# A fused layernorm, Mamba block and gated FFN: layernorm sums from added tiles, no zero products, a scan that begins with one channel pair

## The diff under test

- Chunk 0 is loaded in 8 tiles; DVE adds them as they land, and one product with ones gives the mean. Chunk 1 is added on DVE too (values and squares), one product each. For chunks 2 and 3 four DMAs of GpSimd, three of them adding, sum pairs of tiles into the two tiles of `xin`, and PE makes two products where it made eight.
- Chunk 0 is normalised tile by tile, and PE's first product waits for each tile in turn.
- The products with zeros that opened and closed each `p_ssm` group are gone; the first and last `ssm` product carry the flags.
- The weights of `ssm` for chunk 0 are loaded at once, and some weight loads stand in another order.
- Only `dt` tiles 0 and 1 are made ahead of the scan; 2 and 3 are made inside step (0, 0), where the `g` tiles 2 and 3 are now evicted too. The second `dt` tile of a later pair is ended on DVE, and stored, one step later, between the two halves of the first unit's scan.
- In step 0 of the odd halves and of half 7, the `out` products follow the `f` products.

```diff
-        return f[:n] + out + f[n:] if turns else f + out
+        return f[:n] + out + f[n:] if turns and (half, i) != (1, 0) else f + out
...
-    return f[:turns[0]] + out + f[turns[0]:] if turns else f + out
+    return f[:turns[0]] + out + f[turns[0]:] if turns and i > 0 else f + out
...
+def late_dt_job(h, i):
+    return dt_job(*step_before(h, i)) if (h, i) != (0, 0) else None
...  SyncE
-            x_chunk(0)
-            x_chunk(1)
-            sp.dma_start(pre_wssm, w_ssm[0:8]...)
-            for ch in range(DT):
+            for k in range(HT):
+                sp.dma_start(xn[0][:, k], xT[k, :, toks(0)]).then_inc(x0_in[k], 16)
+            for ch in range(NW):
                 weight(("x", ch), w_x[ch])
-                if ch == 9:
-                    sp.wait_ge(wssm_used, 8)
-                    sp.dma_start(pre_wssm, w_ssm[8:16]...)
-            for j in range(PRE_J):
-                dt_weights(0, j)
-                for k in range(2):
-                    weight(("g", 2 * j + k), w_g[2 * j + k])
+            sp.dma_start(pre_wssm, w_ssm...)
+            sp.dma_start(xn[1][:, :, :], xT[:, :, toks(1)]...)
+            for ch in range(NW, DT):
+                weight(("x", ch), w_x[ch])
+            dt_weights(0, 0)
+            for ch in range(2 * PRE_J):
+                weight(("g", ch), w_g[ch])
+            dt_weights(0, 1)
+            for kind, k in step_tiles(0, 0)[0:2]:
+                weight((0, 0, kind, k), tile_source(0, 0, kind, k))
...  TensorE
-            mean_sum(0, ...); square_sum(0, ...); mean_sum(1, ...)
-            pe.wait_ge(xn_ready, 1)
-            ssm_open(0)
+            warm_up()                  # 4 products with zeros into p_ssm
+            mean_sum(0); square_sum(0)
             for j in range(NI):
                 ...
+                if j == 2:
+                    mean_sum(1)
+                if j == 4:
+                    square_sum(1)
-            square_sum(1, ...)
-            ssm_products(0, NI - 1)
-            ssm_close(0)
             bank_product(("g", 0), xn[0])
-            ssm_square_means(0)
-            bank_product(("g", 1), xn[0])
-            dt_product(0, 0, 0)
-            dt_product(0, 0, 1)
-            bank_product(("g", 2), xn[0])
+            bank_product(("g", 1), xn[0], {4: lambda: ssm_products(0, NI - 1), 6: lambda: ssm_square_means(0)})
+            bank_product(("g", 2), xn[0], {5: lambda: [dt_product(0, 0, k) for k in range(2)]})
...
-                if more and half == 0:
-                    ssm_open(c + 1)
...  mean_sum for chunks 2 and 3
+                    pe.wait_ge(sum_in, 16 * 4 * (e - 1))
+                    pe.wait_ge(srs_full, e)
+                    for k in range(2):
+                        mm = pe.matmul(p_ssm[:, :], lhsT=col(C_ONES, 0, P), rhs=xin[:, k, 0:TC], ...)
...  ScalarE, step (0, 0), after decays(U0, 3)
+                        for k in range(2):
+                            gate_tile(0, 1, k, ("g", 2 + k))
+                        gate_store(0, 1, [("g", 2), ("g", 3)])
+                        dt_tile(0, 1, 1)
...  VectorE
                     scan_first(U0)
+                    if (h, i) == (0, 0):
+                        dt_tile(0, 1, 0)
+                    if late_dt_job(h, i):
+                        dt_tile(*late_dt_job(h, i), 1)
                     scan_rest(U0)
...
                     scan_rest(U1)
-                    if dt_job(h, i):
-                        dt_tile(*dt_job(h, i), 1)
...  GpSimd, chunks 2 and 3
+                    if half == 1 and c + 2 < NCH and 1 <= i <= 4:
+                        add_x(c + 2, i - 1)
```

More of the change, by code:

```diff
@@ L239, in build @@
         p_st = [ps("p_st0"), ps("p_st1")]
-        pre_wssm = hid[:, :, :].rearrange("p k t -> p (k t)")[:, 0:8 * SROWS].rearrange("p (n m) -> p n m", m=SROWS)
+        pre_wssm = hid[:, :, :].rearrange("p k t -> p (k t)")[:, 0:DT * SROWS].rearrange("p (n m) -> p n m", m=SROWS)
+        x_sum = [hid[:, 7], hid[:, 4]]
+        first_sq = [*(hid[:, 3 + k] for k in range(5)), *(dtb[:, k] for k in range(3))]
         ln_sq = [xin[:, 0, 0:TC], xin[:, 1, 0:TC]]
@@ L331, in staged_before, with squares_before, square_products_before @@
             return 1 + max(n for key, n in G_NO.items() if key[0] < h)
+        def squares_before(e):
+            return (0, HT, HT + 2, 2 * HT + 2, 3 * HT + 2)[e]
+        def square_products_before(e):
+            return (0, HT, HT + 1, 2 * HT + 1, 3 * HT + 1)[e]
         def combine_job(h, i):
@@ L356, in dt_weights, with tile_source @@
                     sp.dma_start(wdt[:, k], w_dt[2 * j + k]).then_inc(wdt_full[k], 16)
-            def x_chunk(e):
-                sp.dma_start(xn[e % 2][:, :, :], xT[:, :, toks(e)].rearrange("k p t -> p k t")).then_inc(x_in[e % 2], 16)
+            def tile_source(h, i, kind, k):
+                if kind == "x":
+                    return w_x[2 * i + k]
+                if kind == "g":
+                    return w_g[2 * gate_job(h, i)[1] + k]
+                if kind == "f":
+                    return (w_1 if first_layer(k) else w_2)[k % CHUNK_F // 16 * GRP + k % 8]
+                return w_o[2 * i + k]
             def scan_unit(U):
@@ L372, in scan_unit @@
                 sp.dma_start(unit[:, U % NU], spill[ch, :, :, half_toks(h)]).then_inc(unit_in[U % NU], 16)
-            sp.dma_start(par[:, :], params).then_inc(params_in, 16)
-            x_chunk(0)
-            x_chunk(1)
-            sp.dma_start(pre_wssm, w_ssm[0:8].rearrange("n p m -> p n m")).then_inc(pre_wssm_full, 16)
-            for ch in range(DT):
-                weight(("x", ch), w_x[ch])
-                if ch == 9:
-                    sp.wait_ge(wssm_used, 8)
-                    sp.dma_start(pre_wssm, w_ssm[8:16].rearrange("n p m -> p n m")).then_inc(pre_wssm_full, 16)
-            for j in range(PRE_J):
-                dt_weights(0, j)
-                for k in range(2):
-                    weight(("g", 2 * j + k), w_g[2 * j + k])
+            for k in range(HT):
+                sp.dma_start(xn[0][:, k], xT[k, :, toks(0)]).then_inc(x0_in[k], 16)
+                if k == 3:
+                    sp.dma_start(par[:, :], params).then_inc(params_in, 16)
+            for ch in range(NW):
+                weight(("x", ch), w_x[ch])
+            sp.dma_start(pre_wssm, w_ssm.rearrange("n p m -> p n m")).then_inc(pre_wssm_full, 16)
+            sp.dma_start(xn[1][:, :, :], xT[:, :, toks(1)].rearrange("k p t -> p k t")).then_inc(x_in[1], 16)
+            for ch in range(NW, DT):
[6 more added lines that the diff above has]
+                weight((0, 0, kind, k), tile_source(0, 0, kind, k))
             sp.wait_ge(bc_stored, 32)
@@ L401, in _ @@
                     for n, (kind, k) in enumerate(tiles):
[L402 to L410, removed]
+                        if (h, i) != (0, 0) or n >= 2:
+                            weight((h, i, kind, k), tile_source(h, i, kind, k))
                         if n == 3:
@@ L431, in _, with product @@
         def _(pe):
-            def product(out, key, rhs, start=True, stop=True):
+            def product(out, key, rhs, start=True, stop=True, between={}):
                 n = W_NO[key]
@@ L435, in product @@
                 for k in range(8):
+                    if k in between:
+                        between[k]()
+                    if key == ("x", 0):
+                        if k < 7:
+                            pe.wait_ge(first_ready, k + 1)
+                        else:
+                            pe.wait_ge(xn_ready, 1)
                     mm = pe.matmul(out, lhsT=wts[:, n % NW, k], rhs=rhs[:, k],
-                                   start=start and k == 0, stop=stop and k == 7)
+                                   start=start and k == 0, stop=stop and k == 7, skip_group_check=bool(between))
@@ L438, in product, with bank_product @@
                 mm.then_inc(product_done, 1)
-            def bank_product(key, rhs):
+            def bank_product(key, rhs, between={}):
                 b = bank(key)
                 wait(pe, evacuated[b], turn(key))
-                product(pm[b][:, :], key, rhs)
-            def mean_sum(e, out):
-                pe.wait_ge(x_in[e % 2], 16 * (e // 2 + 1))
-                if e == 1:
[L448 to L452, removed]
@@ L454, in square_sum, with warm_up, mean_sum @@
-            def square_sum(e, out, scratch, ks=range(HT)):
-                if e >= 2:
-                    pe.wait_ge(centered, HT * (e + 1))
+                product(pm[b][:, :], key, rhs, between=between)
+            def warm_up():
+                pe.wait_ge(zeros_set, 1)
+                for _ in range(4):
+                    pe.matmul(p_ssm[:, :], lhsT=zeros[:, 0:1].to_broadcast([P, P]), rhs=zeros[:, 0:1].to_broadcast([P, TC]),
+                              start=True, stop=True)
+            def mean_sum(e):
+                if e < 2:
+                    pe.wait_ge(x_summed, e + 1)
```

(176 more changed lines are left out.)

35 lines of the change are left out of this document (15 added, 20 removed).

## What the kernel has to compute

```python
xn = _layernorm(x)                              # (x - mean) / sqrt(var + 1e-5), over channels
# Mamba branch on xn, D_IN = 2048, N = 16, R = 64
x_, gate = split(xn @ W_in.T)
u  = silu(causal_conv4(x_) + conv_b)
ts, Bm, Cm = split(u @ W_x.T); each rms-normalised
dt = softplus(ts @ W_dt.T + b_dt)
state = state * exp(dt * A) + (dt * u) * B      # scan over the tokens
y  = (sum_n state * C + u * D) * silu(gate)
s  = y @ W_out.T
# FFN branch on the same xn, F = 4096
g  = silu(gelu(xn @ w1 + b1) @ w2 + b2)
out = x + s * g
```

## Where the time went without the edit

| what | value |
|---|---|
| time, median of 3 runs | 3365.92 us (3362.59 to 3370.19) |
| time of the profiled execution | 3370.61 us |
| its span | 3368.8 us |
| busy: PE, DVE, ACT, POOL | 3301.9, 2987.2, 1898.8, 554.0 us (98%, 89%, 56%, 16%) |
| granted clock of PE, mean | 0.993 |
| first `x` product starts | 37.83 us after the start |
| last sum of squares of chunk 0, on the chain | ends at 26.18 us |
| one operation that normalises a whole chunk | 4.43 us on DVE |
| first state scan (L875) starts | 236.93 us |
| eviction of the first `g` tile of step (0, 0) | starts at 244.48 us on ACT |
| last scan unit's `yin` ready, on DVE | 3316.5 us; first product that reads it is 3338 us |

### Profiler output for the unedited kernel

One profiled execution on the slowest core, in us unless ns is written; L12 is line 12 of the kernel. 1 busy time (PEld: TensorE's weight loads), 2 busy tenths in 40 slices (PEclk: granted clock), 3 DMA queues, 4 the chain that ended last, 5 costly groups with the idle time before them and its releaser, 6 DMA issues.

```text
span 3368.8 us, 28214 instructions
## 1 busy us (share of the span) xinstructions
PE 3301.9 (98%) x8600; PEld 1624.3 (48%) x8600; DVE 2987.2 (89%) x2464; ACT 1898.8 (56%) x3669; POOL 554.0 (16%) x707
## 2 busy tenths in 40 slices
PE   8999999999999999999999999999999999989999
PEld 3334444454444545545444554555444555545457
DVE  3259989999889999999888999999998999989994
ACT  2167666466667444567657544557767555445451
POOL 0001111112111111122211111112221211121220
PEclk9999999999999999999999999999999999999999
DMA  3247766889778777898878877789888888888987
GB/s 133 87 161 188 185 191 177 225 216 229 193 213 246 197 202 207 234 217 212 206 196 230 212 203 189 202 250 217 210 211 218 234 208 214 210 226 210 221 208 218
DMA packets 257814, 691.13 MB, mean 205 GB/s; under 512 B 34432, under 2 KB 89728, under 8 KB 253568
## 3 DMA queue, kind: packets, MB, share of 16 engines
q0 software_dynamic: 86896, 278.96, 42.2%
q1 hardware_dynamic: 145072, 336.97, 30.2%
q10 hardware_dynamic: 25696, 73.41, 6.0%
HBM read 389.35 MB, written 105.12 MB: 147 GB/s over the span
## 4 chain that ended last, share of the span: by engine, by line
PE 87%; DVE 5%; issue 3%; DMA 3%; ACT 1%; SPq 0%; DVEq 0%; ACTq 0%; POOL 0%; POOLq 0%
PE pm L436 71%; PE p_out L436 10%; PE p_st L496 2%; PE p_ssm L483 1%; DVE work L875 1%; DVE work L864 1%; DMA xn<-in_xT 1%; DMA work<-work 1%; DVE work L883 1%; PE p_ssm L450 1%; DMA wts<-in_w_o 0%; DMA wts<-in_w_g 0%; PE p_st L436 0%; PE p_st L459 0%; ACT decay L604 0%
## 5 line engine op out<-in xcount | busy, mean ns | idle before, releaser
L436 PE MATMUL pm<-xn,wts 128*128 128x512 f32 x4096 | 1790.9, 595 | 14.9 <-DMA wts<-in_w_g 7.9
L436 PEld LDWEIGHTS pm<-xn,wts 128*128 128x128 f32 x4096 | 778.0, 191 | 997.9 <-issue 995.7
L875 DVE TENSOR_TENSOR_SCAN work<-decay,work 128x1028 f32<-128x1028 f32 x512 | 1149.4, 2286 | 8.8
L604 ACT ACTIVATE decay<-unit,aneg 128x256 f32<-128x256 f32 x2048 | 864.3, 496 | 244.2 <-DVE work L875 233.2
L436 PE MATMUL pm<-hid,wts 128*128 128x512 f32 x2048 | 890.3, 593 | 1.0 <-ACT hid L678 1.0
L436 PEld LDWEIGHTS pm<-hid,wts 128*128 128x128 f32 x2048 | 387.7, 190 | 488.9 <-issue 486.5
L883 DVE TENSOR_TENSOR work<-work,cbc 128x2048 f32<-128x2048 f32 x256 | 585.7, 2288 | 28.7 <-DMA cbc<-bc_d 15.7
L864 DVE TENSOR_TENSOR work<-bbc,dtu 128x2048 f32<-128x2048 f32 x256 | 585.6, 2288 | 4.9 <-DMA work<-work 0.5
L1042 POOL DMA_DIRECT2D work<-work x255 | 224.8, 881 | 1697.9 <-DVE carry L885 1673.1
L436 PE MATMUL p_out<-yin,wts 128*128 128x256 f32 x1824 | 406.0, 381 | 15.4 <-issue 15.4
L436 PEld LDWEIGHTS p_out<-yin,wts 128*128 128x128 f32 x1824 | 347.3, 191 | 89.7 <-issue 45.1
(11 more groups left out here) (102 smaller groups left out, 1703.8 us busy)
## 6 DMA issues: line engine op xcount, KB each, us to landing
work<-work POOLq DMA_DIRECT2D x382, 514.0 KB, 6.2
wts<-in_w SPq DMA_DIRECT2D x256, 512.0 KB, 5.0
wts<-in_w_o SPq DMA_DIRECT2D x128, 512.0 KB, 4.4
unit<-spill SPq DMA_DIRECT2D x128, 384.0 KB, 5.2
wts<-in_w_x SPq DMA_DIRECT2D x64, 512.0 KB, 4.3
wts<-in_w_g SPq DMA_DIRECT2D x64, 512.0 KB, 4.5
g_d<-stage POOLq DMA_DIRECT2D x128, 256.0 KB, 7.1
spill<-ut ACTq DMA_DIRECT2D x76, 256.0 KB, 4.1
```

Of the source, the lines that this page charges most:

```text
L436: mm = pe.matmul(out, lhsT=wts[:, n % NW, k], rhs=rhs[:, k], start=start and k == 0, stop=stop and k == 7)
L604: ins = act.activation(decay[:, block_no % 2, n, 1:], unit[:, U % NU, 0], ACT.Exp, scale=aneg[:, a:a + 1])
L875: dve.tensor_tensor_scan(flat, decay[:, n % 2].rearrange("p n t -> p (n t)"), flat, 0.0, ALU.mult, ALU.add).then_inc(decay_free, 1)
```

## Forecast, written ahead of the run

The prediction took PE, busy for 98% of the span, as the bound, with DVE second at 89%. Its terms, 24 + 15 + 10 + 9 = 58 us saved, gave 3308 us, 8 times in 10 between 3288 and 3334.

## Timing with the edit

About level: a run takes 0.37% less time than it did.

| | before | after |
|---|---|---|
| time, median of 7 runs each | 3367.77 us (3362.29 to 3374.44) | 3354.66 us (3353.15 to 3357.76) |
| ratio, 95% interval | 1 | 0.9963 (0.9952 to 0.9975) |
| span of the profiled execution | 3368.8 us | 3354.0 us |
| busy PE, DVE | 3301.9, 2987.2 us | 3273.8, 2998.4 us |
| first `x` product, in PE's timeline | 37.67 us | 30.67 us |

The change saves 13 us, where 58 were forecast. PE lost 28 us of work, but the span shrank by 14.8 us only: the rest came back as waits. These are PE's waits in the kernel after (line, what ended the wait: total us, times, longest); they answer to the earlier trace rows.

A forecast was written before the change was run, and what follows sets the result against it.

The forecast's parts named there:

- The prologue: Work before the scan loop: 36 us gained on PE, less an estimated 12 us stall, net 24 us.
- the start: Chunk 0's mean by two matmuls and tile-wise normalisation let the first product start earlier: 11 us in all.
- The one product for the mean: Chunk 0's mean at the start: 16 matmuls taking 9.52 us become two, worth 8 us.
- The stall at the `g` tiles: Before step (0, 0): g tiles 2 and 3 hold two of four banks, an estimated 12 us stall of PE.
- Less work on PE later: After the prologue, 36 matmuls for means and zero products go from PE: 15 us gained.
- The waits for `x` and the root: Later chunks: PE no longer waits for x (9.3 us) or the root (7.6 us); 10 us counted as gained.
- The wait at half 7: The 15.1 us wait at half 7's start falls behind the f products; DVE gives back some: 9 us gained.
- The strongest way to the other side: DVE's 90.9 us wait for dt tiles doubles and the scan becomes the bound: 91 us lost, 3399 us.

## Review

### Why the prediction was too large

The prediction held PE for the bound and added up the work and the waits that the change takes from it: 58 us. The kernel became 13 us faster (3367.77 to 3354.66 us, ratio 0.9963). It became faster because PE starts the loop some 23 us ahead and later has 10 us less of products for the means. Most of this was lost again, and the main cause is a pair of moves inside the same change, of about equal weight: the `out` products behind the FFN products (12 us) and DVE's subtraction of the mean behind the rest of a scan (11 us). With both put back the kernel took 3332.93 us.

- **The prologue, forecast as 24 us net: right as a sum, with luck in its terms.** PE leads by 22.5 us at the first `out` product of half 1. At the first product of step (0, 0) the lead was 32.1 us (222.81 against 190.71 us) where 36 were forecast. Within it, the start was over-sized: 11 us forecast, 4.7 us measured at the first `ssm` product (65.1 against 60.4 us). The one product for the mean ends at 14.3 us against 19.1 us, 4.8 us earlier where 8 were forecast, as the adds end only at 12.1 us. The lower clock, which the forecast for the start put at nothing, took more: the 16 matmuls for the squares took 9.97 instead of 7.52 us, while ScalarE waited 4.6 us for them, and the 64 first matmuls on `x` took 29.91 instead of 27.63 us. The stall at the `g` tiles was forecast as 12 us: PE waited 8.9 us and ran the next 32 matmuls in 16.88 instead of some 14.0 us.
- **Less work on PE later, 15 us: right in kind.** With the means of chunks 2 and 3 by eight products again the kernel took 3365.58 us, 10 to 11 us more, for 10.3 us of products. The products with zeros were not tried alone; the lead grew by 0.9 us where one pair of matmuls with zeros went. By the prediction's own price, 36 matmuls at 0.47 us would be 17 us, not 15; they follow one another at 0.43 us (16 in 6.86 us), which gives 15.
- **The waits for `x` and the root, of which 10 us were counted: wrong, they brought nothing.** They were 9.3 and 7.6 us before; after, PE waits 12.6 us for the squares and 6.8 us for the normalisation. The failed step was to take a wait off PE without asking when the next link of that chain is ready. The same change had moved DVE's subtraction of the mean behind the rest of a scan: `x` of chunk 3 landed at 1724 us and was subtracted from 1748 us, while ScalarE stood idle for 12.4 us. With the subtraction put back the kernel took 3343.84 us, 11 us less, and the wait for the squares was 4.4 us.
- **The wait at half 7, counted as 9 us gained: wrong in sign.** The step that failed reads "falls behind the f products". It overlooked that the `out` products stood between the first-layer products of the FFN and the second-layer ones, which need the gelu of all eight. Without them PE waits for ScalarE, whose gelu stands behind decays in its list: 20.6 us where 15.1 us had been, and 7.6 us more in half 3, where only 0.3 us had been. With the old order of these products put back, the kernel took 3342.62 us, 12 us less; the new order alone, put into the kernel before, made it 14 us slower (3381.68 us).
- **The strongest way to the other side, `dt` tiles inside the scan doubling DVE's wait: it did not happen.** The wait went from 90.9 us to 66.2 us, plus 25.1 us for another operand. With the tile put back into its own step, the subtraction standing where it was before in both, the time stayed the same within its interval (0.9918 against 0.9933), and so did the sum of DVE's waits (127 us).

With the order and the subtraction both put back the kernel was 35 us faster than before: 22 us of the miss come from these two moves. What then is left to the forecast is 23 us. About 6 of them are half 7's wait, of which 12.3 us remain with the old order, as the scan of half 6 had come forward hardly more than PE: 3 us gained where 9 were counted. About 4 are the waits at the squares and the normalisation, 10.5 us where 16.9 us had stood: 6 gained where 10 were counted. About 6 are five small waits of 1.1 to 2.2 us spread over the loop (8.9 us, against 3.3 us of such waits before), and 1.5 the prologue. The rest, some 6 us, is not settled; about 4 of them lie within the scatter of single profiles (the spans differ by 38 us where the medians differ by 35). No run took the wait at half 7 away or split the prologue, so their shares are read from traces only.

### What to carry to other kernels

In a list that an engine runs in order, a product that waits may also be the filler that hides someone else's latency. Before moving it, look at what will stand next to each other (here the products that `hid` is made of and those that read it) and when the engine between them gets to its part. And a wait taken from the bounding engine is worth only the distance to the next operand of the same chain: follow it to the end, with the places that its steps have in the other engines' lists. The products taken from the means counted in full here (10 to 11 us for 10.3), the 16.9 us of waits for `x` and the root did not.

### What the runs showed of the hardware

The granted clock of TensorE fell in the first microseconds in spite of four products with zeros ahead of the work. The stretches of the changed kernel (window, its length, then busy us and count of PE, PEld, DVE, ACT, POOL, then the granted clock, DMA share, GB/s):

```profile
0.00:10.00 10.00, 5.41 (x8) 2.08 (x8) 3.09 (x8) 1.70 (x2) 0.20 (x4) 1.00 0.79 248
10.00:20.00 10.00, 6.33 (x7) 2.35 (x8) 6.96 (x12) 4.95 (x9) 0.00 (x0) 0.56 1.04 379
20.00:30.00 10.00, 5.69 (x12) 2.19 (x10) 3.52 (x2) 1.84 (x2) 0.00 (x0) 0.84 0.30 114
30.00:35.00 5.00, 4.33 (x5) 1.85 (x6) 4.74 (x8) 0.00 (x0) 0.00 (x0) 0.50 0.00 0
35.00:40.00 5.00, 5.00 (x13) 2.30 (x12) 0.00 (x0) 0.00 (x0) 0.00 (x0) 0.99 0.00 0
```

Three of the same stretches of the kernel before, where the sums of chunks 0 and 1 kept PE at work:

```profile
10.00:20.00 10.00, 9.05 (x16) 3.41 (x15) 0.92 (x2) 0.19 (x1) 0.00 (x0) 1.00 1.06 391
30.00:35.00 5.00, 4.88 (x12) 1.90 (x10) 4.96 (x2) 0.00 (x0) 0.00 (x0) 1.00 0.00 0
35.00:40.00 5.00, 3.27 (x8) 1.56 (x9) 5.00 (x7) 0.00 (x0) 0.00 (x0) 1.00 0.00 0
```

And ScalarE's root for chunk 0 in the changed kernel, with its wait for PE's squares:

```profile
25.73 0.69 ACT L772 ACTIVATE dtb<-p_st,par 128x512 f32<-128x512 f32 x1 [4.57 <-PE p_st L492]
```

The products with zeros ended at 6.3 us, PE then sat idle for 5.9 us, and the stretch behind it was granted 0.56; after the 5.0 us of idle ahead of the first `x` product it was granted 0.50, that is the lower level, 1.2 GHz, and 5 matmuls were counted in it (4.33 us busy) against 13 at 0.99. The 1.00 of the first stretch says little: a matmul with zeros took up to 1.22 us in it, where 0.59 us is usual at the full clock. So the kernel that has fewer products in its prologue also ran them at a lower clock; that the missing products are the reason is read from these rows, and no run put them back. The Trainium skill, "TensorE: Matmul & The Clock Gate", section "What's actually happening", says that the throttled state is the default and that activity releases the throttle; the stretches behind idle time agree. No run left the four products with zeros out, so what they bought is not known; a wait of 5.9 us and one of 5.0 us stood between them and the first `x` product, and the clock was at the lower level behind each.
